# Reordering the start of a self attention, and moving a wait inside the output sums of a cross attention

### What does this kernel compute?

```python
x = layernorm(x + self_attn(x))        # 32 query heads of 16, 8 key/value heads, rope, causal, @ Wo.T
x = layernorm(x + cross_attn(x, ctx))  # rmsnorm, 32 heads of 128, position bias, mask; attn @ w_out.T
x = layernorm(x + ffn(x))              # x @ W_base.T + b, and 4 routed rank-8 experts
```

### Which lines change?

In the program of batches 0 and 1, product parts are issued as their operands arrive (first_kv, first_q); batch 1's Q projection is issued together with its K and V projection, ahead of batch 0's stacks; batch 0's stacks use three banks (TA, O0, O1) instead of TA alone. The load of batch 1's input is issued ahead of the causal table and Wout. The split of Wout (high part on ScalarE, low part on VectorE) goes from batch times 0 and 1 to batch time 2, as do the large loads into its place; batch 1's rotation is issued two steps earlier on GpSimd. In cross attention an output sum goes head by head instead of part by part, and the wait for the attention output stands before the second head's products (at_hi before its first, at_lo before its third).

```diff
+    FIRST_STACK_BANKS = (TA, O0, O1, TA, O1, TA)
...
 def sync(sp):
+        sp.wait_ge(s_xlo, 1)
+        sp.dma_start(xT_raw[:], a["xT"][1]).then_inc(s_x, 16)
         sp.dma_start(causal[:], a["causal"]).then_inc(s_const, 16)
         sp.dma_start(wout_raw, a["wout1"]).then_inc(s_o1_in, 16)
...
 def gpsimd(pool):
-            if j == 5 and live(t):
+            if j == (3 if t == 1 else 5) and live(t):
                 pool.wait_ge(s_rq, t + 1)
                 at_least(pool, s_k3lo, t)
+                at_least(pool, s_q3lo, t)
                 nc.gpsimd.tensor_tensor(rot[:], rot_a[:], rot_b[:], ALU.add).then_inc(s_rot, 1)
-            if j == 6 and t == 1:
+            if j == 6 and t == 2:
                 pool.wait_ge(s_wo1, 1)
                 nc.gpsimd.dma_start(acc[:], a["x"]).then_inc(s_res, 16)
...
 def scalar(act):
-        act.wait_ge(s_o1_in, 16)
-        nc.scalar.copy(wout[0][:], wout_raw).then_inc(s_whi, 1)
...
+            if j == 1 and t == 2:
+                act.wait_ge(s_o1_in, 16)
+                nc.scalar.copy(wout[0][:], wout_raw).then_inc(s_whi, 1)
 def vector(dve):
-            if j == 4 and t == 1:
+            if j == 3 and t == 2:
                 dve.wait_ge(s_whi, 4)
                 nc.vector.tensor_tensor(wout[1][:], wout_raw, f32(wout[0][:]), ALU.subtract).then_inc(s_wo1, 1)
 def tensor(pe, kT_taken):
-        pe.wait_ge(s_wkv, 1)
+        def times(out, p, w, q, cs, first=False, last=False):
+            for c in cs:
+                ins = nc.tensor.matmul(out, xT[p][:, 0, c, :], w[q][:, c, :], start=first and c == cs[0],
+                                       stop=last and c == cs[-1])
+            return ins
+        def first_q():
+            halves = range(KC // 2), range(KC // 2, KC)
+            for i in range(2):
+                pe.wait_ge(s_whi, 2 + i)
+                times(QB[:], 0, wq, 0, halves[i], first=i == 0)
+                times(QB[:], 1, wq, 0, halves[i])
+            for i in range(2):
+                pe.wait_ge(s_wq, i + 1)
+                ins = times(QB[:], 0, wq, 1, halves[i], last=i == 1)
+            ins.then_inc(s_q, 1)
+        def first_stack(k):
+            m = STACKS[k]
+            if k == 0:
+                pe.wait_ge(s_k3lo, 1)
+            if k == 2:
+                pe.wait_ge(s_q3lo, 1)
+            if k == 3:
+                pe.wait_ge(s_k3T, 2)
+            if k > 3:
+                pe.wait_ge(s_q3T, k - 3)
+            four(stack_bank(0, k), ...
...
-            if j == 2 and live(t):
+            if j == (0 if t == 1 else 2) and 0 < t < B:
                 at_least(pe, s_y, t - 3)
                 at_least(pe, s_rq, t)
-                if t == 0:
-                    pe.wait_ge(s_wq, 2)
                 x_times(t, QB[:, 0:D // 2], wq, 0, D // 2)
...
-            def output(b, half):
+            def output(b, half, fresh=None):
                 tok = slice((b - half * HALF) * T, (b - half * HALF + 1) * T)
-                product(nc, PX[b % 2][:], [[(at[p][:, half, i, tok], wo[q][:, i, :]) for i in range(HG)]
-                                           for p, q in PARTS]).then_inc(s_out, 1)
+                for i in range(HG):
+                    for p, q in PARTS:
+                        if fresh is not None and i == HG - 1 and (p, q) == PARTS[0]:
+                            pe.wait_ge(s_ah, fresh)
+                        if fresh is not None and i == HG - 1 and p == 1:
+                            pe.wait_ge(s_al, fresh)
+                        ins = nc.tensor.matmul(PX[b % 2][:], at[p][:, half, i, tok], wo[q][:, i, :],
+                                               start=i == 0 and (p, q) == PARTS[0],
+                                               stop=i == HG - 1 and (p, q) == PARTS[-1])
+                ins.then_inc(s_out, 1)
...
                     def out(j):
-                        if j == 0 and s in (0, 2):
-                            pe.wait_ge(s_al, n)
...
-                        output((HALF + 2 * s + j) % B, 0 if s >= 2 else 1)
+                        output((HALF + 2 * s + j) % B, 0 if s >= 2 else 1, n if j == 0 and s in (0, 2) else None)
```

More of the change, by code:

```diff
@@ L207, in self_attention @@
     HB = H1 // 2
+    s_ident = sem("a_ident_in")
     s_const, s_rope, s_x, s_res = sem("a_const_in"), sem("a_rope_in"), sem("a_xT_in"), sem("a_x_in")
@@ L227, in self_attention, with stack_bank @@
     STACKS = (4, 5, 0, 1, 2, 3)
+    FIRST_STACK_BANKS = (TA, O0, O1, TA, O1, TA)
+    def stack_bank(b, k):
+        return FIRST_STACK_BANKS[k] if b == 0 else TA
     def tile(t, j, back):
@@ L239, in sync @@
         sp.dma_start(rope[:], a["rope"]).then_inc(s_rope, 16)
-        sp.dma_start(ident[:], a["ident"]).then_inc(s_const, 16)
+        sp.dma_start(ident[:], a["ident"]).then_inc(s_ident, 16)
+        sp.wait_ge(s_xlo, 1)
+        sp.dma_start(xT_raw[:], a["xT"][1]).then_inc(s_x, 16)
         sp.dma_start(causal[:], a["causal"]).then_inc(s_const, 16)
@@ L243, in sync @@
         sp.dma_start(lnw[:], a["lnw"].partition_broadcast(P)).then_inc(s_const, 16)
-        for b in range(1, B):
+        for b in range(2, B):
             sp.wait_ge(s_xlo, b)
@@ L316, in stack_copy @@
             act.wait_ge(s_t3, 6 * b + nth)
-            src = TA[:].rearrange("p (h t) -> p h t", h=4)
+            src = stack_bank(b, nth - 1)[:].rearrange("p (h t) -> p h t", h=4)
             if m < 4:
@@ L452, in step @@
                 turn(QB, 0, D, 0).then_inc(s_rq, 1)
-            if j == 4 and t == 1:
+            if j == 7 and t == 1:
+                dve.wait_ge(s_const, 32)
+            if j == 3 and t == 2:
                 dve.wait_ge(s_whi, 4)
                 nc.vector.tensor_tensor(wout[1][:], wout_raw, f32(wout[0][:]), ALU.subtract).then_inc(s_wo1, 1)
-                dve.wait_ge(s_const, 48)
             if j == 5 and live(t - 3):
@@ L495, in x_times, with first_kv @@
                                      for p, q in PARTS])
+        def times(out, p, w, q, cs, first=False, last=False):
[3 more added lines that the diff above has]
+            return ins
+        def first_kv():
+            chunks = range(KC)
+            pe.wait_ge(s_whi, 1)
+            pe.wait_ge(s_xhi, 1)
+            times(KVB[:, 0:2 * KV1], 0, wkv, 0, chunks, first=True)
+            pe.wait_ge(s_wkv, 1)
+            times(KVB[:, 0:2 * KV1], 0, wkv, 1, chunks)
+            pe.wait_ge(s_xlo, 1)
+            times(KVB[:, 0:2 * KV1], 1, wkv, 0, chunks, last=True).then_inc(s_kv, 1)
+        def first_q():
[18 more added lines that the diff above has]
+                pe.wait_ge(s_q3T, k - 3)
+            four(stack_bank(0, k),
+                 [q3[:, 8 * m + 2 * i:8 * m + 2 * i + 2, :].rearrange("p h s -> p (h s)") if m < 4 else
+                  k3[:, 4 * (m - 4) + i].rearrange("p two s -> p (two s)") for i in range(4)]).then_inc(s_t3, 1)
         def stack(b, m):
@@ L547, in step @@
                 pv(b, i, n)
-            if j == 0 and live(t):
+            if j == 0 and t == 0:
+                first_kv()
+                first_q()
+            if j == 0 and 0 < t < B:
                 pe.wait_ge(s_xlo, t + 1)
@@ L552, in step @@
                 x_times(t, KVB[:, 0:2 * KV1], wkv, 0, 2 * KV1).then_inc(s_kv, 1)
-            if j == 2 and live(t):
+            if j == (0 if t == 1 else 2) and 0 < t < B:
                 at_least(pe, s_y, t - 3)
                 at_least(pe, s_rq, t)
-                if t == 0:
-                    pe.wait_ge(s_wq, 2)
                 x_times(t, QB[:, 0:D // 2], wq, 0, D // 2)
-            if j == 3 and live(t):
+            if j == (0 if t == 1 else 3) and 0 < t < B:
                 x_times(t, QB[:, D // 2:D], wq, D // 2, D // 2).then_inc(s_q, 1)
@@ L571, in step @@
             if j == 0 and t == 1:
-                pe.wait_ge(s_const, 48)
-            if j < 6 and live(t - 1):
+                pe.wait_ge(s_ident, 16)
+            if j < 6 and t == 1:
+                first_stack(j)
+            if j < 6 and 0 < t - 1 < B:
                 stack(t - 1, STACKS[j])
@@ L1357, in step @@
                     transpose_x2(1)
-                    pe.wait_ge(s_al, n)
                     for j in range(HALF):
                         pe.wait_ge(s_acc, 2 * n - 5 + j)
-                        output(HALF + j, 1)
+                        output(HALF + j, 1, n if j == 0 else None)
                         if j == 1:
```

### What did one profiled run look like?

One profiled execution on the slowest core, in us unless ns is written; L12 is line 12 of the kernel. 1 busy time (PEld: TensorE's weight loads), 2 busy tenths in 40 slices (PEclk: granted clock), 3 DMA queues, 4 the chain that ended last, 5 costly groups with the idle time before them and its releaser, 6 DMA issues.

```text
span 1163.1 us, 20141 instructions
## 1 busy us (share of the span) xinstructions
PE 1113.6 (96%) x6904; PEld 986.4 (85%) x6904; DVE 536.7 (46%) x2002; ACT 545.2 (47%) x1342; POOL 223.6 (19%) x231
## 2 busy tenths in 40 slices
PE   4899999899999999999999999999999999999897
PEld 4899998798888888888888888888888888888785
DVE  3467777545344343434342434343343434343584
ACT  4687877434444444434443434434443434344412
POOL 5444544231010101010110101010101010111052
PEclk9899998899999999999999999999999999999999
DMA  3400100032020110101020202020211101000001
GB/s 138 158 10 11 47 2 2 28 137 78 1 77 25 52 58 18 59 18 59 18 72 5 77 0 77 0 77 1 75 35 41 59 18 59 18 23 1 1 2 72
DMA packets 16600, 49.63 MB, mean 43 GB/s; under 512 B 2480, under 2 KB 4912, under 8 KB 16048
## 3 DMA queue, kind: packets, MB, share of 16 engines
q1 hardware_dynamic: 16272, 44.93, 11.4%
q0 software_dynamic: 288, 4.19, 0.9%
HBM read 47.02 MB, written 2.10 MB: 42 GB/s over the span
## 4 chain that ended last, share of the span: by engine, by line
PE 88%; DVE 4%; ACT 3%; issue 3%; POOL 1%; DMA 1%; SPq 0%; ACTq 0%; POOLq 0%; DVEq 0%
PE bank L595 63%; PE bank L1238 5%; PE bank L1221 5%; PE bank L490 4%; PE bank L533 3%; PE bank L1260 3%; PE bank L1228 2%; PE bank L521 1%; DVE at_lo L1011 1%; ACT at_hi L861 1%; DMA stage<-in_wq 1%; PE bank L1298 1%; DVE sm L419 1%; POOL rot L290 0%; ACT pr L345 0%
## 5 line engine op out<-in xcount | busy, mean ns | idle before, releaser
L745 POOL TENSOR_TENSOR bm<-mask,bias 128x512 f32<-128x512 f32 x64 | 97.7, 1527 | 747.1 <-DVE nmx L999 483.9
L847 ACT ACTIVATE pr<-sm,nmx 128x128 f32<-128x128 f32 x256 | 99.8, 391 | 180.4 <-DVE nmx L999 180.2
L1011 DVE TENSOR_TENSOR at_lo<-bank,at_hi 128x512 fp32r<-128x512 f32 x64 | 44.2, 691 | 257.0 <-ACT at_hi L861 257.0
L1017 DVE TENSOR_TENSOR acc<-acc,bank 128x512 f32<-128x512 f32 x128 | 87.8, 687 | 138.9 <-PE bank L595 138.9
L840 ACT COPY v<-bank 128x256 f32<-128x256 f32 x128 | 47.8, 373 | 128.3 <-PE bank L595 77.0
L595 PE MATMUL bank<-wv_hi,cT_hi 128*128 128x256 f32 x512 | 92.5, 303 | 2.9 <-DVE wv_lo L985 2.9
L595 PE MATMUL bank<-wo_hi,at_hi 128*128 128x512 f32 x256 | 82.6, 404 | 11.1 <-DVE at_lo L1011 5.9
L595 PE MATMUL bank<-wv_lo,cT_hi 128*128 128x256 f32 x512 | 82.3, 283 | 0.0
L595 PE MATMUL bank<-wv_hi,cT_lo 128*128 128x256 f32 x512 | 82.2, 283 | 0.0
L834 ACT COPY kT<-bank 128x512 f32<-128x512 f32 x64 | 37.6, 588 | 90.7 <-PE bank L595 90.7
L419 DVE CUSTOM_DVE_ANT_0 sm<-bank,causal 128x128 f32<-128x128 f32 x256 | 58.8, 285 | 45.3 <-issue 41.8
(11 more groups left out here) (181 smaller groups left out, 2298.2 us busy)
## 6 DMA issues: line engine op xcount, KB each, us to landing
qk_raw<-in_wqk SPq DMA_DIRECT2D x32, 512.0 KB, 4.6
v_raw<-in_wv SPq DMA_DIRECT2D x16, 512.0 KB, 4.4
o_raw<-in_wo SPq DMA_DIRECT2D x16, 512.0 KB, 3.4
xT_raw<-in_xT SPq DMA_DIRECT2D x8, 256.0 KB, 2.8
acc<-in_x POOLq DMA_DIRECT2D x1, 2048.0 KB, 8.2
stage<-in_cT POOLq DMA_DIRECT2D x1, 2048.0 KB, 12.8
bias<-in_bias SPq DMA_DIRECT2D x16, 128.0 KB, 3.1
out<-acc SPq DMA_DIRECT2D x8, 256.0 KB, 2.0
```

The source lines that it names most:

```text
L745: nc.gpsimd.tensor_tensor(bm[:, s % 2], mask[:, HALF * (s // HG):HALF * (s // HG + 1), :], bias[:, s % HG:s % HG + 1, :].broadcast_to([P, ...
L847: e = nc.scalar.activation(pr[:, s % 2, k], sm[:, s % 2, k], ACT.Exp, bias=nmx[:, s % 2, k:k + 1], accum_out=sums[:, s % 2, k:k + 1])
L1011: nc.vector.tensor_tensor(at[1][:, s // HG, s % HG], PO[:], f32(at[0][:, s // HG, s % HG]), ALU.subtract).then_inc(s_al, 1)
L1017: nc.vector.tensor_tensor(acc[:, b], acc[:, b], PX[b % 2][:], ALU.add).then_inc(s_acc, 1)
```

### How long did it take before?

| what | value |
|---|---|
| median of 3 runs | 1169.56 us (1166.43 to 1171.3) |
| profiled execution | 1164.94 us, span 1163.1 us |
| granted TensorE clock, mean | 0.987 |
| PE busy | 1113.6 us (96%) |
| PEld busy | 986.4 us (85%) |
| DVE / ACT / POOL busy | 536.7 (46%) / 545.2 (47%) / 223.6 us (19%) |
| chain that ended last | PE 88%; DVE 4%; ACT 3%; issue 3%; POOL 1%; DMA 1% |

### What was predicted before the run?

TensorE was taken to bound the program (96% busy), so only its empty stretches could be won: 1169.6 less 4.5 (start) less 9 (output sums), about 1156 us, range 1150 to 1163.

### What happened to the run time?

Faster: a run takes 2.3% less time than it did.

The changed kernel takes 1142.43 us (median; 1140.38 to 1143.93) against 1169.58 us before: ratio 0.977, 95% interval 0.9742 to 0.9797, so 27.2 us less. The profiled execution took 1143.93 us, its span is 1142.1 us.

What follows compares the result with a forecast made beforehand.

Steps and rivals of the forecast that it cites:

- the output sums of cross attention: TensorE's 11.1 us idle ahead of these sums should vanish: about 10 us won, say 9 after later waits.
- the start of self attention: First two batches filling the pipe: 6 to 7 us won, 2 us charged for Wout, net about 4.5 us.
- The 1 us taken off for later waits: Cross attention's output sums: of about 10 us won, some is given back in later waits, leaving 9.
- the first stack of batch 1: Self attention's start: this stack, at 32.57 us before, should come some 6 to 7 us earlier.
- the second rotation on GpSimd: Self attention's start: 3.55 us beside Wout's split on VectorE, should take about half without it.
- the end of batch 0's Q: Self attention's start: about 1 us of Q left behind Wq's last split, bringing the rotation some 2 us forward.
- the price of about 2 us: Wout's halves, 1.91 us on ScalarE and 2.28 us on VectorE, fall into the busier third batch time: 2 us charged.
- The way to the other side: Strongest case for a slower kernel: Wout stalls, lower clock and waits inside sums, 1173 us; slower given 0.04.
- waits inside each sum at 0.2 us apiece: Slower case, output sums: two waits inside each of 33 sums, about 13 us in all against 10 won.
- stalls of 4.2 us in the third batch time: Slower case, self attention: Wout's 4.2 us on two busy engines stall the third batch time whole.

### Why was the prediction wrong?

The forecast was 1156 us (1150 to 1163): 9 us from the output sums of cross attention and 4.5 us from the start of self attention. The direction was right, and so were the two places where time was to be won; both sizes were too small, and the kernel took 1142.43 us instead of 1169.58.

**The main cause: the wait for the attention output stood ahead of every second pair of output sums, and each such wait cost TensorE about 0.6 us; moved inside the sum, it costs nothing that the traces show.** With the sums changed alone the kernel took 1152.3 us against 1169.4 (17.1 us less, interval 15.1 to 18.9). With the wait put back ahead of the sum in the changed kernel it took 1161.9 us, against 1140.9 with the wait inside and the old order of the products. In the traces the stretch from the first to the last scores of cross attention fell from 855.3 to 836.3 us: 19.0 us over 31 waited steps (two in each of 16 groups, but for the first) are 0.61 us each. This is 17 to 19 of the 27.2 us; the start of self attention is about 8.

**The step that failed: the price of a wait was read from the idle column.** The profile's page gave 11.1 us of idle time of TensorE ahead of the sums (its idle column), from which the forecast took 10 and then 9 us. The waits cost 19.0 us in the traces and 17.1 us in the measured time, about twice the forecast. A waited sum began 1.04 us behind the start of the product group ahead of it, an unwaited one 0.48 us: 0.56 us, of which the row called 0.39 us idle, since idle time is counted from the recorded end of the last product. In an unbroken stream the next product starts well before that end: products recorded as 0.39 us long start 0.23 us apart. And the two first products behind the wait took 0.54 us instead of 0.46. From scores to scores, the waited step takes 14.04 us and the unwaited one 13.38 us. The rows needed for this were in the trace of before: the waited and the unwaited step stand one after the other. Two pages of the Trainium skill bear on this, though neither gives the price of a wait: "TensorE: Matmul & The Clock Gate", "Step-by-step: what each phase is for", has the drain of one matmul overlap the fill of the next in a back-to-back stream, and "Perfetto Trace Analysis", "Tensor Engine Instruction", says that a matmul's reported end is estimated, not observed. The 0.39 us records 0.23 us apart agree with the overlap; no run here shows the true end of a product.

**The 1 us taken off for later waits: not needed.** Of the 31 steps where the wait had stood, 30 last 13.38 to 13.39 us after the change, as the steps without it did before; the other, in which TensorE also waits for ScalarE, went from 15.51 to 14.85 us. The new place of the wait shows 0.0 us idle. In the step looked at, the late operand at_lo was ready 0.76 us before its first reader (591.04 to 591.80).

**The reordering of the products: no part in it.** The forecast tied the gain to the sum going head by head. With the waits inside but the sums part by part as before, the kernel took 1140.9 us, as with the change. What counts is that the products that do not read the late operand come before the wait.

**The start: 4.5 us forecast, 8.3 us measured (5.4 to 11.0) with the start changed alone, 1160.6 against 1168.9 us.** Of its terms, most were about right against the profiled execution: the first stack of batch 1 came 6.2 us earlier (forecast 6 to 7), the second rotation on GpSimd fell from 3.55 to 1.53 us, about half as forecast, and 2.3 us were given back in the third batch time, from about 26 to 48 us (forecast 2). Only the end of batch 0's Q moved less, 1.0 us instead of 2 (14.9 from 15.94). Its last four products ended 2.8 us behind the last split of Wq (12.06 us), not 1 us, because TensorE ran Q's products slowly: 1.80 us for these four, where they took 1.09 us in an execution with Wout split early, whose Q ended 0.95 us behind the split. What failed is the base of the sum: the profiled execution of before took 1164.94 us where the median is 1169.58, and the forecast took durations of that faster execution off the median. Profiled once more, the kernel before took 1169.09 us and reached cross attention at 243.2 instead of 240.2 us; with the start alone changed it was 236.8 us, 6.4 us earlier. The remaining 1.9 us fit the profiled execution of the changed start, which took 1162.77 us where its median is 1160.62. That the low granted clock is what sets the two executions of the kernel before apart is read from the traces and was not tried by a change.

**Wout later: the price of about 2 us was right (2.3 us), but the move is also what lets the rest work.** With Wout's split put back to the beginning of the changed kernel, one execution took 1147.3 us and reached cross attention at 241.6 us, against 1142.43 and 236.9 with the change: ScalarE waited 5.18 us for Wout to land, batch 1's input was split behind it, and TensorE stood idle for 6.85 us ahead of batch 1's projections, which the change had moved in front of batch 0's stacks.

**The way to the other side** (waits inside each sum at 0.2 us apiece, stalls of 4.2 us in the third batch time, 1173 us): the first did not happen, of the second 2.3 us. Its sum also doesn't hold what it names: two waits of 0.2 us in 33 sums are 13 us by themselves, so the 4.2 us, the clock and the start's gain are not in the 1173 us.

### What carries over to other kernels?

On a busy TensorE, price a wait by the distance from start to start over a waited and an unwaited step of the same kind, not by the idle column: here 0.6 us against 0.35 to 0.39 us idle. A wait for a late operand belongs directly ahead of the first product that reads it, with the products that do not read it put first; the order of the rest did not matter here. Before taking a forecast off a median, see whether the profiled execution had the median's time, and when work is moved ahead in one engine's program, follow what its operands wait for in the others'.

### What did the runs show of the hardware?

The granted clock of TensorE differs from execution to execution of the same program. In the first 30 us of the kernel before it was 1.00 in one trace and 0.89 in another; the kernel with only the output sums changed, whose self attention is the same program, had 0.94 there and came to cross attention at 245.0 us, against 240.2 and 243.2. Behind the last scores it was 0.99 in the first execution and 0.95 in the second, which took 67.6 and 69.2 us there. In the execution with 0.89 TensorE had stood idle for 2.25 us just ahead of its first stack (1.27 us in the other) and for 1.26 us ahead of the second, and then the first groups of four 256-column products of batch 1's Q took 1.00 and 0.86 us from start to start instead of 0.57 and 0.48, the lower of the two levels (1.2 and 2.4 GHz). The Trainium skill, "TensorE: Matmul & The Clock Gate", "What's actually happening", also has one kernel run with a different number of slow matmuls from run to run; these traces agree. With the changed start and Wout late the first 30 us show 1.00 in all four traces. The column is not the whole truth there: batch 0's Q products, from 9.5 us on in the trace of the change, also stand under 1.00, though two of 512 columns took 0.85 us from start to start, where in the execution with Wout split early such pairs took 0.46 us from 10.2 us on.
